# A four-layer decoder on one core: a projection moved in the causal loop, rounded query matmuls in pairs, and half of the plain folds in another stage

### What is the reference?

```
x = x + tanh(g_xattn[0]) * L0_xattn(layernorm(x), ctx)     # causal, 16 heads: a token sees ctx rows up to its own index
x = x + tanh(g_ffn[0])   * L0_ffn(layernorm(x))            # softmax router, top 8 of 64 expert biases
x = x + tanh(g_xattn[1]) * L1_xattn(layernorm(x), ctx)     # latent attention, plain queries
x = x + tanh(g_ffn[1])   * L1_ffn(layernorm(x))            # ternary weights, Hadamard rotation
x = x + tanh(g_xattn[2]) * L2_xattn(layernorm(x), ctx)     # latent attention, roped queries
x = x + tanh(g_ffn[2])   * L2_ffn(layernorm(x))            # Hadamard rotation, silu gate
x = x + tanh(g_xattn[3]) * L3_xattn(layernorm(x), ctx)     # as L0
x = x + tanh(g_ffn[3])   * L3_ffn(layernorm(x))            # top-1 of 8 experts and a shared one
```

### Which lines change?

- In the causal loop `project(p - 3)` stands ahead of `output(p - 2)`.
- The eight plain folds become a class, `PlainFold`. Four of them (j = 0 to 3) run in the top-8 stage in place of `keep_busy` of 36, followed by a `keep_busy` of 8; four stay in the plain stage. In the top-8 stage ACT makes the copies of two steps before the exponential.
- The roped queries' G and the normalized x are split into a rounded high part (ACT's copy) and a low part (a subtraction on DVE). The wide part adds three rounded products in place of each float32 one. G goes through four PSUM banks; the scaling of the normalization stands in DVE's list after the sixth subtraction; the output weights are folded ahead of the norm tiles; wide and narrow parts go by pairs. The low parts of G lie where the queries are written later.
- In both output stages two groups of `keep_busy` stand ahead of the last two token tiles, and the ternary weights are rounded one tile earlier.

```diff
@@ -275,8 +283,17 @@
 
     def scalar_tile(self, act, t):
         act.wait_ge(self.turned_ready, t + 1)
-        act.copy(self.g.xnT[:, :, t * TP:(t + 1) * TP],
+        act.copy((self.split[0] if self.split else self.g.xnT)[:, :, t * TP:(t + 1) * TP],
                  self.turned[:, t % 2, 0:2 * TP].rearrange("p (c n) -> p c n", c=CC)).then_inc(self.xnT_ready, 1)
+
+    def low_tiles(self, dve):
+
+        high, low = self.split
+        for t in range(NT):
+            at = slice(t * TP, (t + 1) * TP)
+            dve.wait_ge(self.xnT_ready, t + 1)
+            dve.tensor_tensor(low[:, :, at], self.turned[:, t % 2, 0:2 * TP].rearrange("p (c n) -> p c n", c=CC),
+                              high[:, :, at].bitcast(F32), ALU.subtract).then_inc(self.low_ready, 1)
 
     def tensor(self, pe):
...
@@ -287,6 +304,8 @@
         pe.wait_ge(self.xn_ready, t + 1)
         if t >= 2:
             pe.wait_ge(self.xnT_ready, t - 1)
+            if self.split:
+                pe.wait_ge(self.low_ready, t - 1)
         for c in range(CC):
             last = pe.transpose(self.turned[:, t % 2, c * TP:(c + 1) * TP],
...
@@ -564,10 +583,10 @@
                         pe.wait_ge(shifted, NP)
                         following.tensor_tile(pe, 0)
                         following.tensor_tile(pe, 1)
+                    if p >= 3:
+                        project(p - 3)
                     if 2 <= p < NP + 2:
                         output(p - 2)
-                    if p >= 3:
-                        project(p - 3)
                     if p == NP + 1:
...
@@ -745,7 +766,10 @@
                         last = pe.matmul(ps_l[0:TP, t * E:(t + 1) * E], g.xnT[:, c, t * TP:(t + 1) * TP], rw[:, c, :],
                                          start=(c == 0), stop=(c == CC - 1))
                 last.then_inc(logits, 1)
-                keep_busy(pe, g, ps_y[:, 0, 0:128], 36)
+                for n in range(part.steps):
+                    part.tensor_step(pe, n)
+                pe.wait_ge(part.a_ready, HP // 2)
+                keep_busy(pe, g, ps_z[:, 0, 0:128], 8)
...
@@ -761,8 +785,11 @@
 
             @block.scalar
             def _(act):
-                act.wait_ge(shifted, 1)
-                act.activation(e[:, :, :], e[:, :, :], ACT.Exp).then_inc(exp_done, 1)
+                for n in range(part.steps):
+                    part.scalar_step(act, n)
+                    if n == 1:
+                        act.wait_ge(shifted, 1)
+                        act.activation(e[:, :, :], e[:, :, :], ACT.Exp).then_inc(exp_done, 1)
...
@@ -963,27 +990,107 @@
...
+class PlainFold:
...
+        self.steps = len(js) + 2
...
+    def tensor_step(self, pe, n):
+        count = len(self.js)
+        if n < count:
+            self.fold_z(pe, n)
+        if 1 <= n <= count:
+            self.fold_y(pe, n - 1)
+        if n >= 2:
+            self.fold_a(pe, n - 2)
...
+    def scalar_step(self, act, n):
+        count = len(self.js)
+        if n < count:
+            self.take_z(act, n)
+        if 1 <= n <= count:
+            self.take_y(act, n - 1)
+        if n >= 2:
+            self.take_a(act, n - 2)
...
+    def fold_z(self, pe, i):
+        j, IC = self.js[i], self.IC
+        if i >= 2:
+            pe.wait_ge(self.z_ready, i - 1)
+        for u in range(2):
+            last = pe.matmul(self.ps_z[0:IC, i % 2, u * 128:(u + 1) * 128], self.w.wqrT[:, j, u * IC:(u + 1) * IC],
+                             self.w.wkrT[:, j, :, :], start=True, stop=True)
+        last.then_inc(self.z_done, 1)
...
+    def fold_y(self, pe, i):
+        j = self.js[i]
+        pe.wait_ge(self.z_ready, i + 1)
+        if i >= 2:
+            pe.wait_ge(self.y_ready, i - 1)
+        for e in range(2):
+            for u in range(2):
+                last = pe.matmul(self.ps_y[:, i % 2, e * 128:(e + 1) * 128], self.w.wcqT[:, u, 2 * j + e, :], self.z[:, i % 2, u, :, :],
+                                 start=(u == 0), stop=(u == 1))
+        last.then_inc(self.y_done, 1)
...
+    def fold_a(self, pe, i):
+        j = self.js[i]
+        pe.wait_ge(self.y_ready, i + 1)
+        if i >= 2:
+            pe.wait_ge(self.a_ready, i - 1)
+        for c in range(CC):
+            for e in range(2):
+                at = (2 * c + e) * 128
+                last = pe.matmul(self.ps_a[:, i % 2, at:at + 128], self.w.wq[:, 2 * j + e, c * 128:(c + 1) * 128],
+                                 self.y[:, i % 2, e, :, :], start=True, stop=True)
+        last.then_inc(self.a_done, 1)
...
+    def take_z(self, act, i):
+        act.wait_ge(self.z_done, i + 1)
+        if i >= 2:
+            act.wait_ge(self.y_done, i - 1)
+        act.copy(self.z[:, i % 2, :, :, :].rearrange("p u e n -> p (u e n)"), self.ps_z[0:self.IC, i % 2, 0:256]).then_inc(self.z_ready, 1)
...
+    def take_a(self, act, i):
+        act.wait_ge(self.a_done, i + 1)
+        src = self.ps_a[:, i % 2, :].rearrange("p (c e v n) -> p c e v n", c=CC, e=2, v=2)
+        for e in range(2):
+            last = act.copy(self.w.a_out[:, self.js[i], :, e, :], src[:, :, e, e, :])
+        last.then_inc(self.a_ready, 1)
...
+        rest = PlainFold(a, w, range(HP // 2, HP), ps_z, ps_y, ps_q)
...
@@ -1000,47 +1107,12 @@
...
+                for n in range(rest.steps):
+                    rest.tensor_step(pe, n)
                 norm.tensor(pe)
                 pe.wait_ge(norm.xnT_ready, NT)
                 out_weights_tensor(pe, f, wkv, wo)
-                pe.wait_ge(a_ready, HP)
+                pe.wait_ge(rest.a_ready, HP // 2)
...
@@ -1054,32 +1126,8 @@
...
+                for n in range(rest.steps):
+                    rest.scalar_step(act, n)
                     if n == 2:
                         norm.root(act)
...
@@ -1123,12 +1172,16 @@
...
-        G = a.sb("G", [128, CC, 2, NH * LO])
+        G = a.sb("G", [128, CC, 2, NH * LO], F32R)
         z = a.sb("z", [128, 3 * QUADS, 2, 2, DC])
         ur = a.sb("u_roped", [128, BUF, 4, HALF])
+        xh = nc.alloc_sbuf_tensor_at("q2_x_high", [128, CC, T], F32R, offset=g.xnT_at)
+        xl = a.sb("x_low", [128, CC, T], F32R)
+        Gl = [nc.alloc_sbuf_tensor_at(f"q2_G_low{k}", [128, CC, 2, 4 * LO], F32R, offset=g.q_at + 4 * T * 2 * (k + 1)) for k in range(QUADS - 1)]
+        Gl.append(a.sb("G_low", [128, CC, 2, 4 * LO], F32R))
...
-        norm = Norm(nc, a, g, turned=ps_q[:, 1, :, :], moments=True)
+        norm = Norm(nc, a, g, turned=ps_q[:, 1, :, :], moments=True, split=(xh, xl))
...
@@ -1168,18 +1221,19 @@
...
                 for h in range(NH):
-                    if h >= 2:
-                        pe.wait_ge(g_ready, h - 1)
+                    if h >= 4:
+                        pe.wait_ge(g_low, h - 3)
                     for c in range(CC):
-                        last = pe.matmul(ps_g[:, 0, h % 2, c * DQ:(c + 1) * DQ], wq[:, h, c * 128:(c + 1) * 128], wcq[:, h, :],
+                        last = pe.matmul(ps_g[:, h // 2 % 2, h % 2, c * DQ:(c + 1) * DQ], wq[:, h, c * 128:(c + 1) * 128], wcq[:, h, :],
                                          start=True, stop=True)
                     last.then_inc(g_done, 1)
-                norm.tensor(pe)
-                pe.wait_ge(norm.xnT_ready, NT)
                 pe.wait_ge(came_o, 48)
                 out_weights_tensor(pe, f, wkv, wo)
+                pe.wait_ge(f["taken"], HP)
+                norm.tensor(pe)
+                pe.wait_ge(norm.low_ready, NT)
                 pe.wait_ge(z_ready, 3 * QUADS)
-                pe.wait_ge(g_ready, NH)
+                pe.wait_ge(g_low, NH)
...
@@ -1187,17 +1241,17 @@
...
-                            at = (3 * k + t) * 128
-                            last = pe.matmul(ps_g[:, n % 2, v, 0:HALF], G[:, c, v, at:at + 128], g.xnT[:, c, h * HALF:(h + 1) * HALF],
-                                             start=(c == 0), stop=(c == CC - 1))
+                            at, x = (3 * k + t) * 128, slice(h * HALF, (h + 1) * HALF)
+                            to, high, low = ps_g[:, n % 2, v, 0:HALF], G[:, c, v, at:at + 128], Gl[k][:, c, v, t * 128:(t + 1) * 128]
+                            pe.matmul(to, high, xh[:, c, x], start=(c == 0), stop=False)
+                            pe.matmul(to, high, xl[:, c, x], start=False, stop=False)
+                            last = pe.matmul(to, low, xh[:, c, x], start=False, stop=(c == CC - 1))
...
                         pe.wait_ge(q_taken, 2 * group - 2)
-                    if group == 1:
-                        pe.wait_ge(f["taken"], HP)
...
@@ -1206,11 +1260,13 @@
...
-                for n in range(NU + 2):
+                for n in range(0, NU + 2, 2):
                     if n < NU:
                         wide(n)
+                        wide(n + 1)
                     if n >= 2:
                         narrow(n - 2)
+                        narrow(n - 1)
...
@@ -1221,9 +1277,9 @@
...
-                             ps_g[:, 0, h % 2, 0:CC * DQ].rearrange("p (c v n) -> p c v n", c=CC, v=2)).then_inc(g_ready, 1)
```

(24 more changed lines are left out.)

111 lines of the change are left out of this document (36 added, 75 removed).

### What did one profiled run look like?

How to read it: one execution, slowest core, us unless ns; L and a number is a source line. 1 busy time by engine, 2 the same in 40 slices (tenths; PEclk the granted TensorE clock), 3 DMA queues, 4 the chain that set the end, 5 groups by cost and what they waited for, 6 DMA issues and landing times. The chain is left out here.

```text
span 1687.7 us, 39518 instructions
## 1 busy us (share of the span) xinstructions
PE 1581.1 (94%) x17116; PEld 1224.6 (73%) x17128; DVE 912.8 (54%) x1656; ACT 649.4 (38%) x931; POOL 667.1 (40%) x482
## 2 busy tenths in 40 slices
PE   6889899999999997889998999999999989888998
PEld 3476688888888875675334888888888869645465
DVE  5950566666766626762445565555656253467212
ACT  3534344445444433334011544444454423144221
POOL 5314664456544101622854646544562011071101
PEclk9999899999999998899998999999999999999999
DMA  7015564645554123004123654455532030051502
GB/s 226 6 33 124 115 153 115 145 109 116 116 130 103 26 89 112 1 14 125 34 55 81 139 133 103 96 116 130 128 71 60 3 114 2 4 236 44 169 23 63
DMA packets 66413, 154.47 MB, mean 92 GB/s; under 512 B 14924, under 2 KB 44172, under 8 KB 65376
## 3 DMA queue, kind: packets, MB, share of 16 engines
q1 hardware_dynamic: 65472, 150.10, 35.3%
q0 software_dynamic: 768, 1.84, 0.4%
HBM read 87.51 MB, written 5.51 MB: 55 GB/s over the span
## 5 line engine op out<-in xcount | busy, mean ns | idle before, releaser
L1525 DVE TENSOR_REDUCE latent_psW<-latent_psW 128x1 f32<-128x500 f32 x654 | 418.5, 682 | 190.9 <-PE latent_psW L1422 190.5
L1503 ACT ACTIVATE latent_w<-latent_psS 125x896 f32<-125x896 f32 x384 | 352.0, 920 | 433.7 <-PE latent_psS L1440 430.0
L1450 PEld LDWEIGHTS latent_psO<-latent_val,latent_w 125*64 125x64 f32 x10752 | 323.6, 138 | 30.7 <-issue 17.1
L1450 PE MATMUL latent_psO<-latent_val,latent_w 125*64 125x65 f32 x10752 | 340.9, 223 | 0.0
L1439 PE MATMUL latent_psS<-latent_qA,latent_kA 128*125 128x448 f32 x768 | 290.2, 378 | 3.8 <-DVE latent_qB L1541 2.3
L1440 PE MATMUL latent_psS<-latent_qB,latent_kB 128*125 128x448 f32 x768 | 282.5, 368 | 0.0
L1422 PE MATMUL latent_psW<-latent_kA,latent_qA 128*128 128x500 f32 x654 | 214.8, 398 | 3.2 <-DMA latent_qA<-latent_qh 2.0
L1439 PEld LDWEIGHTS latent_psS<-latent_qA,latent_kA 128*125 128x125 f32 x768 | 143.1, 186 | 31.1 <-ACT latent_w L1503 4.5
L1440 PEld LDWEIGHTS latent_psS<-latent_qB,latent_kB 128*125 128x125 f32 x768 | 143.6, 187 | 20.1
L1422 PEld LDWEIGHTS latent_psW<-latent_kA,latent_qA 128*128 128x128 f32 x654 | 124.5, 191 | 20.5 <-DVE latent_psW L1525 5.7
L908 POOL TENSOR_TENSOR latent_rawT<-latent_rawT,latent_ropeT 128x1000 f32<-128x1000 f32 x48 | 110.6, 2332 | 34.2 <-DMA latent_rawT<-in_ctx_cols 22.0
(11 more groups left out here) (379 smaller groups left out, 2161.4 us busy)
## 6 DMA issues: line engine op xcount, KB each, us to landing
latent_qA<-latent_qh SPq DMA_DIRECT2D x128, 112.0 KB, 2.4
...
```

The source lines that it names most:

```text
L1450: last = pe.matmul(sums[r:r + 64, c, :], w[t % ROUND][:, c * 128 + r:c * 128 + r + 64], val[b % 2][:, t, :], start=(t == 0 and c == 0), st ...
L1503: act.activation(w[t % ROUND][:, :].rearrange("p (h n) -> p h n", h=2), psS[0:KP, t % 2, :, 0:GH], ACT.Exp).then_inc(exp_done, 1)
L1525: dve.tensor_reduce(bank[:, THIRD + j:THIRD + j + 1], bank[:, 0:THIRD], mybir.AxisListType.X, ALU.max).then_inc(max_ready, 1)
```

### What were the times without the change?

| | |
|---|---|
| median of 3 runs | 1689.52 us (1686.58 to 1691.33) |
| profiled execution | 1689.53 us, span 1687.7 us |
| mean granted clock of PE | 0.977 |
| busy: PE, DVE, ACT, POOL | 94%, 54%, 38%, 40% of the span |
| causal layer 0 | 12.0 to 94.3 us |
| top-8 feed-forward | 94.3 to 119.2 us |
| plain queries | 119.2 to 170.8 us |
| latent attention, layer 1, and its output | 170.8 to 618.9, to 656.0 us |
| ternary feed-forward | 656.0 to 756.6 us |
| roped queries | 756.6 to 903.8 us |
| latent attention, layer 2, and its output | 903.8 to 1352, to 1386.2 us |
| Hadamard feed-forward | 1386.2 to 1472 us |
| causal layer 3, experts | 1472 to 1551, to 1687 us |

### What did the forecast say?

PE was taken to bound the roped loop, with waits on ACT or DVE chains in other stages. The terms -14.5 - 5.0 - 4.1 - 0.6 - 3.4 = -27.6 take 1689.5 to 1662 us, range 1653 to 1675.

### Did it help?

Run time went down by 1.5%.

The changed kernel takes 1667.11 us (median of 4 runs, 1664.22 to 1667.47), the kernel before 1690.42 beside it (4 runs, 1686.58 to 1695.24): 0.9849 of it, 95% interval 0.9824 to 0.9874, or 23.3 us less. In a later comparison it is 0.9855 [0.9831, 0.9880]. 1662 was forecast, 1656 to 1669 for the likeliest case. The profiled execution has a span of 1665.7 us, 22.0 less than the one before.

What follows compares the result with a forecast made beforehand.

Steps and rivals of the forecast that it cites:

- roped queries: Roped queries' stage: rounded matmuls by pairs shorten the loop, the start gets longer; -14.5 us (-11 to -17).
- causal layers: Causal loops: `project` fills PE's wait for ACT ahead of `output`, period 7.00 to 6.24 us; -5.0 us for both layers.
- plain folds: Plain stage: four folds fewer save PE 8.5 us, a 3.1 us stall behind the key cast and clock take some; -4.1.
- top-8: Top-8 stage: table load delays exponential and transposes 1.2 us, less PE idle time and full clock outweigh it; -0.6 us.
- output stages and what follows each: Earlier ternary weights and fillers: first output stage -1.6, ternary -0.8, second output stage +0.5 with Hadamard -1.0 together; -3.4 in all.
- Roped loop: Wide and narrow loop of the roped queries: rounded matmuls 0.20 us apart, by pairs, 8.16 us per pair; -18.0 us.
- Roped start: Roped stage ahead of the wide loop: DVE subtractions, scaling stall and slower norm tiles; +2.8 us, half clock +0.7 besides.
- Rival 1: Roped loop: rounded matmuls go by 0.25 us instead of 0.20, so the roped stage gains 0; 1676 us, chance 13%.
- rival 2: Roped loop: the ring of three buffers makes a chain of PE, DVE and POOL, up to 1711 us; chance 4%.
- Rival 4: Clock falls at the wide loop's start and the plain stage's stall, each 2 us more than priced; 1666 us, 9%.
- rival 3: Plain, top-8 and output stages: the small parts cancel through stall, table load and fillers, +1; 1671 us, chance 12%.

Runs made afterwards that it cites:

- E5: The changed kernel with three identity matmuls as fillers behind every second norm tile of the roped stage; 1665.05 us in one run.
- E7: The changed kernel without the fillers ahead of the last two token tiles of both output stages; 1668.13 us in one run.
- E9: The changed kernel with POOL's key products in the first causal layer waiting for DVE's scaling of all eight tiles; 1664.4 us in one run.
- E4: The changed kernel with the normalization's scaling on DVE behind all sixteen subtractions instead of the sixth; 1666.7 us in one run.
- E10: The changed kernel with five follow-up edits together: late scaling, roped-stage fillers, later key cast, dummy exponential with fewer fillers, POOL's wait; 1655.38 us, 0.9781 of the kernel before.
- E1: The kernel before with only `project` moved ahead of `output` in the causal loop; 1686.26 us, 0.9968 of the kernel before.
- E8: The changed kernel with a dummy exponential heading ACT's list in the top-8 stage and 2 fillers instead of 8; 1661.67 us in one run.
- E11: The changed kernel once more, unedited, for a second profile; 1668.23 us, 0.9855 of the kernel before.

### Why was the prediction right?

Mechanism and sign held, and the sum was 5.6 us too good for the profiled execution (-22.0 against -27.6). Some of the closeness is luck: misses on both sides cancel in part, and the start of layer 0 alone, which the forecast didn't have, is worth some 4 us by chance. Term by term, forecast and then measured between the two profiles:

| step | forecast | measured |
|---|---|---|
| roped queries | -14.5 | -12.7 |
| causal layers | -5.0 | +0.2 and -2.5 |
| plain folds | -4.1 | -5.9 |
| top-8 | -0.6 | 0.0 |
| output stages and what follows each | -3.4 | -2.2 and +0.6 |
| all else | 0 | +0.6 |

- *Roped loop: right.* From the first wide record to the stage's end 15.5 us went (116.86 to 101.39). At full clock it would have been 99.6 (E5), so 17.3 went of the 18.0: the pair takes 8.23, not 8.16. The half clock at its start costs 1.8 (E5), not 0.7: all ten records until the clock rose.
- *Roped start: right in sum by luck.* It is +2.8 as forecast, but the folds z took 2.05 less in this execution (G begins at 7.06 us into the stage, not 9.11). Against the executions of the old code with the same head, whose wide loop begins at 28.33, the 33.15 of after (782.38 - 749.23) are 4.8 more. The mis-sized term is PE's stall behind the scaling: "G ends some 0.6 us later" left out the slow records behind the stall. Where these don't come (E7 and E9, with the same code and head), G takes 0.5 more than before (13.58 against 13.09), and the wide loop begins at 31.30, 3.0 more: there the forecast holds without luck. And the scaling needn't have stood there at all: E4 gives back 3.9 at once.
- *Causal layers: the loop right, its effect hidden in layer 0.* The loop falls 3.0 us in each layer (2.5 forecast), in every profile with the edit. Layer 0 still shows no gain, since this execution drew the slow start and the profile of before the other. With like starts it is 81.18 against 77.5 to 79.7, and 85.26 against 81.3 to 83.3. The other part that was mis-sized is the end behind the loop, forecast to give back 0.15. From the last subtraction to the stage's end are 18.7 us in all four layers of the kernel before. With the edit they are 18.3 in 13 of 24, 19.7 to 20.0 in ten and 21.4 in one. Layer 3 of after has 19.8:

```profile
1514.31 1.09 PE L549 MATMUL xattn_ps_t<-all_ident,xattn_scores 128*128 128x128 f32 x8 [2.04 <-DVE xattn_scores L688]
...
1520.58 1.91 PE L572 MATMUL xattn_ps_y<-xattn_w__172_18732,xattn_outT 128*112 128x256 f32 x4
```

  PE, which now gets done sooner, waits 2.04 us for DVE (0.58 before), and six us later four records of `project` take 1.91 instead of some 1.1, at half clock. The wait is there in E10's layer 3 too, where the clock stays up; why it falls in one and not in the other is open.
- *Plain folds: 1.8 better.* The stall is 2.31, not 3.1, and no clock is lost behind it.
- *Top-8: no gain.* The delay was forecast at 1.2; the exponential and the transposes come 1.6 later in the trace (101.50 against 99.88, 109.59 against 107.97), in a stage that starts 0.02 later; PE too gets done with folds and fillers only then. What the full clock gives back covers just that; against E1's execution, in which the old stage took 24.31, it is a loss of 0.6. The table load is in the path: E8 takes it out and, with fewer fillers, gains 1.0. Of the Trainium skill's drain that comes with a table load (ScalarE: Activation LUTs, What ACT_TABLE_LOAD costs; about 1380 ns) this trace again shows none: 0.02 us between the copy ahead and the load, and 0.02 us between load and exponential.
- *Output stages: half right.* The first gained 2.0 (earlier weights; its fillers alone lose 0.6, E7). That holds where the stage starts at full clock, as in the kernel before; in five of the ten profiles with this change its first 4 us run at half clock, and it takes 36.6 to 36.8, only 0.3 to 0.4 less than before. The ternary stage's -0.8 failed: its clock falls after the wait at the boundary. The second pair of stages gave +0.6 where -1.0 was forecast, +1.3 and -0.7; in E11 it is +0.4 and -0.7. So the fillers' delay is 0.4. The other 0.9 of this execution come ahead of the fillers, where DVE waits for a load of the next stage's weights, which in the kernel before had landed by then:

```profile
1350.88 0.62 DVE L2109 TENSOR_SCALAR ffn_w__153_18412<-ffn_w__153_18412,ffn_w__154_18413 128x256 f32<-128x256 f32 x2 [0.72 <-DMA ffn_w__161_18420<-in_had]
```

  Second output stage and Hadamard stage together take 119.8 to 122.6 us in the ten profiles with fillers, 120.6 to 120.8 in the three of before's code and 122.4 in E7: no gain of this part is shown.

Rival 1 (rounded records 0.25 apart) falls by the 0.20, rival 2 (the ring) by DVE's idle time in every pair. Rival 4 (the clock) held in part at the wide start, not at the plain stage; rival 3's delays are real in the top-8 stage and, at 0.4, in the second output stage, and small.

Open: why the key products, and the starts of other stages, get the one clock or the other. E9's wait was not met by full-clock key products, so that it prevents the slow start is argued from the rows, not shown.
